# Layer statistics by accumulating ScalarE passes, and the expert weights' low part a chunk later

## The edit

The bn_stats and bn_aggr instructions of VectorE are gone. ScalarE adds up each tile in an `Identity` pass (`moments`), VectorE turns the four sums into negated means, ScalarE adds up the squares of the centred values (`spread`) and takes the root. Each pass is waited for before the next. `low_e(s)` moves from the end of chunk s into chunk s + 1, ahead of the rotation of block 2.

```diff
--- before.py
+++ after.py
@@ -98,8 +98,10 @@
         wrow = sb("wrow", [P, 4, P])
         wexp = sb("wexp", [P, 4])
         wscale = sb("wscale", [P, 4])
-        stat = sb("stat", [P, CT, 6])
-        mv = [sb(f"mv{i}", [P, CT, 2]) for i in range(2)]
+        sums = [sb(f"sums{i}", [P, CT]) for i in range(2)]
+        mean = [sb(f"mean{i}", [P, CT]) for i in range(2)]
+        squares = [sb(f"squares{i}", [P, CT]) for i in range(2)]
+        unused = sb("unused", [P, D])
         std = [sb(f"std{i}", [P, CT]) for i in range(2)]
         rstd = [sb(f"rstd{i}", [P, CT]) for i in range(2)]
         less = [sb(f"less{i}", [P, CT]) for i in range(2)]
@@ -141,6 +143,7 @@
         const = sem("const")
         pool_step = sem("pool_step")
         stats = sem("stats")
+        moved = sem("moved")
         std_ok = sem("std_ok")
         xn_ok = sem("xn_ok")
         xT_ps = sem("xT_ps")
@@ -353,9 +356,21 @@
 
         @block.scalar
         def _(act):
-            def deviation(s, b):
+            def moments(s, j, b):
+                act.wait_ge(x_in[s], 16)
+                for t in range(CT):
+                    nc.scalar.activation(unused[:, :], acc[:, b * TT + j * CT + t, :], ACT.Identity,
+                                         accum_out=sums[b][:, t:t + 1]).then_inc(moved, 1)
+                    act.wait_ge(moved, ONE + 2 * CT * s + t + 1)
+
+            def spread(s, j, b):
                 act.wait_ge(stats, ONE + s + 1)
-                nc.scalar.activation(std[b][:, :], mv[b][:, :, 1], ACT.Sqrt, bias=eps[:, :]).then_inc(std_ok, 1)
+                for t in range(CT):
+                    nc.scalar.activation(unused[:, :], acc[:, b * TT + j * CT + t, :], ACT.Square, bias=mean[b][:, t:t + 1],
+                                         accum_out=squares[b][:, t:t + 1]).then_inc(moved, 1)
+                    act.wait_ge(moved, ONE + 2 * CT * s + CT + t + 1)
+                nc.scalar.activation(std[b][:, :], squares[b][:, :], ACT.Sqrt, bias=eps[:, :], scale=1.0 / D
+                                     ).then_inc(std_ok, 1)
 
             def high_x(s, b):
                 for k in range(KC):
@@ -388,9 +403,11 @@
                 nc.scalar.copy(part[k][:, 0, :], rot[k][:, :]).then_inc(high_ok[k], 1)
 
             act.wait_ge(const, ONE + 2)
-            deviation(0, 0)
+            moments(0, 0, 0)
+            spread(0, 0, 0)
             normal_x(0, 0, 0)
-            deviation(1, 1)
+            moments(1, 0, 1)
+            spread(1, 0, 1)
             act.wait_ge(w_step, ONE + WQ)
             for parts, whole, cols, of in QKV_PARTS:
                 nc.scalar.activation(parts[:, 0, :, cols], whole[:, :, cols], ACT.Copy, scale=wscale[:, of:of + 1]
@@ -421,9 +438,11 @@
                         high(s - 1, 3)
                     if more:
                         high_x(s + 1, 1 - b)
+                    if not last:
+                        moments(s + 2, j + 1, b)
                     high(s, 0)
                     if not last:
-                        deviation(s + 2, b)
+                        spread(s + 2, j + 1, b)
                     high(s, 1)
                     copy_v(s, j, b)
                     if not last:
@@ -439,27 +458,15 @@
 
         @block.vector
         def _(dve):
-            def tile_of(j, b, t):
-
-                return acc[:, bass.ds(j * CT + b * TT + t, 1), :].rearrange("p o d -> p (o d)")
-
-            def norm_a(s, j, b):
-                base = (CT + 1) * s
-                for t in range(CT):
-                    dve.sem_inc(carrier, 1)
-                    nc.vector.bn_stats(stat[:, t, :], tile_of(j, b, t)).then_inc(norm_step, 1)
-                for t in range(CT):
-                    dve.wait_ge(norm_step, ONE + base + t + 1)
-                    dve.sem_inc(carrier, 1)
-                    ins = nc.vector.bn_aggr(mv[b][:, t, :], stat[:, t, :])
-                ins.then_inc(stats, 1)
+            def norm_a(s, b):
+                dve.wait_ge(moved, ONE + 2 * CT * s + CT)
+                nc.vector.tensor_scalar_mul(mean[b][:, :], sums[b][:, :], -1.0 / D).then_inc(stats, 1)
 
             def norm_c(s, b):
                 dve.wait_ge(std_ok, ONE + s + 1)
                 nc.vector.reciprocal(rstd[b][:, :], std[b][:, :]).then_inc(norm_step, 1)
-                dve.wait_ge(norm_step, ONE + (CT + 1) * (s + 1))
-                nc.vector.scalar_tensor_tensor(out=less[b][:, :], in0=mv[b][:, :, 0], scalar=-1.0, in1=rstd[b][:, :],
-                                               op0=ALU.mult, op1=ALU.mult).then_inc(less_ok, 1)
+                dve.wait_ge(norm_step, ONE + s + 1)
+                nc.vector.tensor_tensor(less[b][:, :], mean[b][:, :], rstd[b][:, :], ALU.mult).then_inc(less_ok, 1)
 
             def low_x(s, b):
 
@@ -538,13 +545,11 @@
                                         ).then_inc(split_ok[k], 1)
 
             dve.wait_ge(const, ONE + 2)
-            dve.wait_ge(x_in[0], 16)
-            norm_a(0, 0, 0)
+            norm_a(0, 0)
             norm_c(0, 0)
             dve.wait_ge(w_in, ONE + 32)
             max_qkv()
-            dve.wait_ge(x_in[1], 16)
-            norm_a(1, 0, 1)
+            norm_a(1, 1)
             scale_qkv()
             norm_c(1, 1)
             low_x(0, 0)
@@ -573,19 +578,20 @@
                         scale_e()
                     if more:
                         low_x(s + 1, 1 - b)
+                    if not first:
+                        low_e(s - 1)
                     rope(s, j, 2)
                     if not last:
-                        dve.wait_ge(x_in[s + 2], 16)
-                        norm_a(s + 2, j + 1, b)
+                        norm_a(s + 2, b)
                     split(s, 0)
                     rope(s, j, 3)
                     if not last:
                         norm_c(s + 2, b)
                     split(s, 1)
-                    low_e(s)
 
             for j in range(CHUNKS):
                 body(j, j == 0, j == CHUNKS - 1)
+            low_e(LAST)
 
             steps = [0]
```

## What the kernel has to compute

```python
def _layernorm(x, axis=-1, eps=1e-05):
    m = jnp.mean(x, axis=axis, keepdims=True)
    v = jnp.var(x, axis=axis, keepdims=True)
    return (x - m) / jnp.sqrt(v + eps)
...
qkv = X @ Wqkv
...
Q = _rope(Q)
K = _rope(K)
scores = jnp.einsum('bhnd,bhmd->bhnm', Q, K) * scale
...
gate_logits = x @ gate_w.T + gate_b
...
expert_out = jnp.einsum('td,edh->teh', x, expert_w) + expert_b[None, :, :]
out = jnp.einsum('te,teh->th', combine_w, expert_out)
...
xn = _layernorm(x, axis=-1)
x = x + _L0_attn_ref(xn, ...) + _L0_ffn_ref(xn, ...)
```

## The kernel as it stood

| | |
|---|---|
| time, median of 3 | 1077.73 us (1076.81 to 1077.88) |
| the profiled execution's own time | 1075.56 us |
| its span | 1073.6 us |
| busy in the span: PE, DVE, ACT, POOL | 948.7, 889.7, 721.4, 389.9 us |
| stretch 66 to 82 us: PE, DVE, ACT, POOL busy | 12.82, 14.92, 8.81, 12.66 of 16 us |
| granted TensorE clock in that stretch | 0.89 of full speed |

### One profiled run, no edit

The page is one execution under the profiler, slowest core; times in us unless marked ns, Lnnn a source line. Parts: engine busy times, 40 slices in busy tenths (PEclk is TensorE's granted clock), DMA queues, the critical chain, the costliest instruction groups (busy, mean ns, idle before and its releaser), DMA issues. The chain is left out here.

```text
span 1073.6 us, 21406 instructions
## 1 busy us (share of the span) xinstructions
PE 948.7 (88%) x7722; PEld 387.7 (36%) x7722; DVE 889.7 (83%) x1215; ACT 721.4 (67%) x1574; POOL 389.9 (36%) x499
## 2 busy tenths in 40 slices
PE   3777734699899999999999999999999899999798
PEld 2443421223243333334433433344334233332265
DVE  6899877998789998898889888988898799975854
ACT  3355420188678877886888788868887788789532
POOL 4777820099830032213221322132212344355300
PEclk8788975599899999999999999999999899999899
DMA  9465523120110025325441543254424321122022
GB/s 326 175 216 215 207 99 101 37 74 2 50 51 2 2 61 150 116 57 152 129 119 55 154 132 115 60 149 129 119 51 119 99 60 46 37 60 60 21 73 84
DMA packets 81789, 106.36 MB, mean 99 GB/s; under 512 B 10007, under 2 KB 58774, under 8 KB 80662
## 3 DMA queue, kind: packets, MB, share of 16 engines
q1 hardware_dynamic: 75158, 87.18, 26.0%
q0 software_dynamic: 6528, 17.83, 6.2%
HBM read 67.13 MB, written 37.49 MB: 97 GB/s over the span
## 5 line engine op out<-in xcount | busy, mean ns | idle before, releaser
L1233 DVE TENSOR_REDUCE blk<-psP 128x2 f32<-128x1024 f32 (+2 forms) x576 | 639.5, 1160 | 94.2 <-PE psP L1403 47.0
L1177 ACT ACTIVATE probs<-psS 128x512 f32<-128x512 f32 (+3 forms) x1280 | 588.4, 541 | 187.3 <-PE psS L1441 180.6
L1441 PE MATMUL psS<-Qs,Ks 50*128 50x512 f16 (+3 forms) x1280 | 323.1, 356 | 9.3 <-ACT probs L1177 6.1
L1400 PE MATMUL psP<-Ks,Qs 48*128 48x512 f16 (+3 forms) x1280 | 287.2, 367 | 37.7 <-DVE blk L1233 20.9
L1491 PE MATMUL psO<-probs,Vs 128*32 128x512 f32 (+3 forms) x2560 | 302.9, 548 | 9.6 <-POOL probs L1094 8.4
L1094 POOL TENSOR_SCALAR_AFFINE_SELECT probs<-probs 128x512 f32<-128x512 f32 x128 | 82.1, 642 | 308.7 <-ACT probs L1177 307.3
L1441 PEld LDWEIGHTS psS<-Qs,Ks 50*128 50x128 f16 x1280 | 93.0, 94 | 236.8 <-ACT probs L1177 147.8
L1400 PEld LDWEIGHTS psP<-Ks,Qs 48*128 48x128 f16 x1280 | 75.9, 95 | 153.6 <-DVE blk L1233 109.8
L1117 POOL DMA_INDIRECT xn<-norm_scratch,ids x72 | 68.2, 948 | 130.2 <-PE psP L1455 118.2
L1403 PE MATMUL psP<-later,eye 64*128 64x128 bf16 x1024 | 91.5, 223 | 0.0
L1491 PEld LDWEIGHTS psO<-probs,Vs 128*32 128x32 f32 x2560 | 51.8, 108 | 93.8 <-issue 69.6
(11 more groups left out here) (175 smaller groups left out, 713.6 us busy)
## 6 DMA issues: line engine op xcount, KB each, us to landing
xn<-we_scratch SPq DMA_DIRECT2D x72, 256.0 KB
expert_scratch<-xn SPq DMA_DIRECT2D x36, 256.0 KB, 2.2
v_scratch<-vst SPq DMA_DIRECT2D x8, 1024.0 KB, 3.9
qk_scratch<-part SPq DMA_DIRECT2D x32, 256.0 KB, 2.7
Vs<-v_scratch SPq DMA_DIRECT2D x16, 512.0 KB, 4.3
Ks<-qk_scratch SPq DMA_DIRECT2D x96, 64.0 KB
Qs<-qk_scratch SPq DMA_DIRECT2D x96, 64.0 KB, 2.3
acc<-x SPq DMA_DIRECT2D x8, 512.0 KB, 9.2
```

What stands on the lines that cost most here:

```text
L1177: nc.scalar.activation(probs[u % NPR][:, h, q0:CH], psS[:, n % SB, q0:CH], ACT.Exp, scale=exp_scale).then_inc(s_read[n % SB], 1)
L1233: nc.vector.tensor_reduce(out, src, AX.X, ALU.max).then_inc(item_ok[slot], 1)
L1400: ins = pe.matmul(psP[:, slot, at:at + w], Qs[r][rows, qt // CT, p, t * P:(t + 1) * P], Ks[r][rows, kc, p, 0:w], start=True, stop=True)
L1441: pe.matmul(psS[:, n % SB, q0:CH], Ks[r][rows, kt // CT, p, kt % CT * P:(kt % CT + 1) * P], Qs[r][rows, c, p, q0:CH], start=True, stop=Tru ...
```

## Measured

Change in run time: +0.49%.

| | before | after |
|---|---|---|
| time, median of 8 runs each | 1076.20 us (1075.58 to 1077.88) | 1081.87 us (1080.37 to 1082.76) |
| span of the profiled execution | 1073.6 us | 1079.1 us |
| end of `project` (last VectorE instruction starts) | 160.45 us | 166.51 us |
| first matmul of `attend` | 168.23 us | 174.37 us |
| first transpose of `output` | 1016.17 us | 1021.62 us |

The ratio after to before is 1.0049, 95% interval 1.0038 to 1.0060: about 5.3 us more, where 7.3 were forecast (1085 against 1077.73 us). The whole difference is there when `project` ends (6.06 us in these two profiles); `attend`, from its first matmul to the first transpose of `output`, takes 847.25 us against 847.94 and gives 0.7 back.

A forecast was written before the change was run, and what follows sets the result against it. The prediction took a loop through VectorE and ScalarE to bound projection's repeated chunks: about 6 us more over five chunks, plus about 2 at the start, in sum 7 to 8 us more. It forecast 1085 us, range 1079.5 to 1090.5.

The forecast's parts named there:

- the Square passes lie on the loop: In projection chunks, four Square passes stand between the mean and ScalarE's in-order work behind them, adding 3.2 us by estimate.
- The Identity passes fit into a wait: In each projection chunk, ScalarE's four added Identity passes fit into its wait for GpSimd.
- A loop of 15.5 us against 14.26, 6 us over five chunks: Repeated projection chunks: low part, mean and four Square passes lengthen each to 15.5 us, about 6 us more over five.
- the estimated 0.8: ScalarE's accumulating passes in projection: one waited for and giving a sum takes 0.8 us, against 0.52 pipelined.
- 0.87: Added to the projection loop besides the passes: about 0.67 us for the low part and 0.2 for the mean.
- the later low part removes VectorE's 1.04 us wait for the expert weights: In a projection chunk, making the low part a chunk later removes VectorE's 1.04 us wait for ScalarE's weight copy.
- About 2 us of the start: Start of projection: serial statistics passes of two chunks delay it some 6.5 us; 4.8 is slack, about 2 stay.
- The last two chunks, "little to win": End of projection: the last two chunks have no statistics and little to win; no size given.

## Afterwards

### Why the direction and the total held, and which terms failed

The change made the kernel 0.49% slower (0.38 to 0.60), 1081.87 us against 1076.20. The main cause is the start: with the statistics of only the first two chunks put back on VectorE the kernel took 1077.84 us, a ratio of 1.0011 to the kernel before against 1.0049, so about 4.1 of the 5.3 us. The second is the low part of the expert weights made a chunk later: moved alone it gave 1.0017, 1.8 us; put back alone it took off 1.4 us. The accumulating passes of the later chunks alone gave 0.9991, about 1 us less, with zero just inside the interval. The three add up to 4.9 us. In the prediction the order was the other way round: about 6 us for the repeated chunks and 2 for the start.

**That the time goes up, and that the Square passes lie on the loop.** The loop runs from VectorE's mean through ScalarE's four Square passes and all that ScalarE does behind them to VectorE's split and rotations and the next mean. That the passes lie on it held: two of four Square passes left out in each chunk from the third on made the kernel 3.6 us faster (1078.23 us); two of four Identity passes left out changed nothing that can be told from zero (1081.74 us against 1081.87, a chunk of 14.49 us with and without them). The Identity passes fit into a wait, as was forecast. That the time goes up held too, but not for the reason given: the loop that was to carry three quarters of the cost carried 1.2 us of it.

**A loop of 15.5 us against 14.26, 6 us over five chunks.** This term was mis-sized: a chunk takes 14.49 us, 0.23 more, 1.2 us over five. A pass that is waited for and read out takes 0.63 us (0.51 for the pass, 0.19 for the read of the sum, partly overlapped) and not the estimated 0.8, which is 0.7 us of the difference. The rest, 0.3 us, is that the split no longer follows a low part but ScalarE's cast directly (5.03 us from root to split, not 5.27) and that the low part and the mean cost slightly less than 0.87. Nor do those 1.2 us come from the passes: with the low part at its own chunk's end and the passes in place, a chunk took 14.20 us with ScalarE's start and 14.14 with VectorE's. The Trainium skill ("ScalarE: Activation LUTs", *What ACT_TABLE_LOAD costs*) gives 186 ns + 0.833 ns per element for an activation, and 93 ns more for a per-partition operand; for 256 columns that works out at an estimated 0.40 and 0.49 us. The trace agrees within 16 ns: 415 and 508 ns, 93 apart.

**That the later low part removes VectorE's 1.04 us wait for the expert weights.** This step failed. The instruction behind a wait was moved, and the next one waits instead: VectorE's split waited 1.56 to 2.7 us for a cast that ScalarE makes after the weights, in program order. The kernel before already shows it: that cast ended at 100.30 us (timeline of 90 to 100 us), and the split stood at 100.49, so it could come at most 0.2 us earlier:

```profile
99.70 0.60 ACT L388 CAST part<-rot 128x512 f16<-128x512 f32 x1
```

The 0.67 us of the low part, which the wait used to cover, then lie on the path. With the move alone and VectorE's statistics the chunk went from 14.26 to 14.6 us.

**About 2 us of the start.** The forecast was a delay of 6.5 us, of which 4.8 would be hidden because GpSimd took up its first product only 4.8 us after the first rotation. This term was too small: the runs show 4.1 us, and 4.8 between the two kernels that have the low part at its old place. The delay of the first rotation came near, 6.9 us against 6.5, but in part by luck: the sixteen passes took 9.4 us and not 12.8 at the estimated 0.8 each, while the first mean took 2.46 us where those of the repeated chunks took 0.17. The slack was read on one path only. GpSimd began 2.26 us later, as forecast, because in the kernel before it was busy with other data (casts and sums of the biases, from 29.64 us) until then. But the third chunk's mean, which VectorE makes behind its first three rotations, was ready at 39.42 us (38.41 plus 1.01) where ScalarE was free at about 37.6 and waited 1.87 us; with the start left to VectorE it was ready at 33.25, before ScalarE took it up at 35.17. So the first split of block 2 came at 46.99 us instead of 42.68.

**The last two chunks, "little to win".** Nothing was allowed for a loss there. From the split of block 2 to the first gate operation it took 23.93 to 23.97 us in the three profiles with the low part at its own chunk's end, and 24.7 to 27.8 us in the five with it moved; 26.00 in the changed kernel. In that stretch TensorE's granted clock was 0.80 of full speed against 0.93 before, and the six matmuls of the last query and key block took 2.74 us against 1.47, the lower of its two levels (1.2 and 2.4 GHz); in the kernel before it was the six matmuls of the block ahead that took 2.74. The stretch in the kernel before and in the changed one (length, busy time of PE, PEld, DVE, ACT, POOL, clock):

```profile
114.81:138.78 23.97, 15.25 (x84) 8.09 (x84) 20.74 (x37) 8.93 (x18) 20.79 (x15) 0.93 0.60 213
```

```profile
119.50:145.50 26.00, 17.98 (x84) 9.08 (x84) 20.25 (x37) 9.25 (x18) 22.73 (x16) 0.80 0.55 193
```

The moved instruction isn't all of it. With two Identity passes a chunk left out and the low part moved just the same, the stretch began at the same time and was 1.3 us shorter, at a granted clock of 0.86:

```profile
119.48:144.15 24.67, 16.52 (x84) 8.68 (x84) 20.59 (x38) 9.04 (x18) 21.47 (x15) 0.86 0.59 210
```

And some of it came back in the gate chain, 21.01 us in the changed kernel against 21.67. From that split to VectorE's last instruction of the stage it is 47.0 us against 45.6, 1.4 more; over the eight profiles it is 45.6 to 46.6 us with the low part at its own chunk's end and 46.2 to 47.9 with it moved, and these ranges overlap. How much of the 1.4 us is the moved instruction, how much the clock and how much scatter from one profile to the next stays open, and why the clock fell wasn't tested.

**The sum.** 7 to 8 us were forecast and 5.3 measured. The total lay inside the range, but by luck, through errors of opposite sign: the loop was 4.8 us too high (6 against 1.2), the start about 2 and the end about 1.4 too low.

### What to carry to other kernels

An instruction taken out of one engine's full schedule is worth nothing if another engine's in-order work comes back to it: draw the loop through all engines. Before an instruction is moved from behind a wait, look at what the next instruction waits for: if that is a later instruction of the same producer, the wait only moves, and the moved work, which had been covered, is added elsewhere.

Price the start apart from the repeated chunks. A method that is a fair swap in the steady state can cost several microseconds where nothing overlaps it, and slack at the start must be read for each path that leaves the delayed work, not for one of them.

### What the runs showed of the hardware

- A ScalarE pass with a sum is two instructions, here 0.42 us (Identity) or 0.51 us (Square with a bias from memory) and 0.19 us for the read of the sum. With a wait after each, passes follow one another at 0.54 and 0.63 us.
- `Identity` ahead of the first `Sqrt` brought a second table load of 1.28 us, at 4.51 and at 14.01 us, where the kernel before had one, at 8.58 us for `Sqrt`, which served all that followed until the `Exp` at the end of the stage. The first of the two fell into a wait (ScalarE's first pass started at 6.70 us); the one ahead of `Sqrt` lies on the path of the start in both kernels, so the added load is no part of the later start.
- Small instructions of VectorE lasted many times longer beside instructions of GpSimd. A product of 128 x 4 elements took 1.22 us and ended with GpSimd's sum, where the same product took 0.16 us at 15.85 us; a mean of that size took 2.46 us beside GpSimd's memsets and 0.17 in the repeated chunks; GpSimd's product went from 1.27 to 1.78 us beside VectorE's low part. In the timeline of the kernel after:

```profile
85.96 1.27 POOL L350 TENSOR_TENSOR rot<-rot,swp 128x512 f32<-128x512 f32 x1
...
86.04 1.22 DVE L469 TENSOR_TENSOR less<-mean,rstd 128x4 f32<-128x4 f32 x1
...
95.36 0.75 DVE L561 SCALAR_TENSOR_TENSOR wep<-we_sb,wscale,wep 128x512 f16<-128x512 f32 x1
...
95.46 1.78 POOL L346 TENSOR_TENSOR swp<-swp,trig 128x512 f32<-128x512 f32 x1
```

  The Trainium skill ("SBUF — State Buffer", *Who interferes with whom*) says that the two engines share a port pair which one instruction holds exclusively while the other blocks. The first two rows agree: the small product ends at 87.26 us, GpSimd's sum at 87.23.
